# Issuing the copies that fill the first half of the first stack ahead of the others, most of them by the sync engine

**Profile.** The page is one execution under the profiler, slowest core; times in us unless marked ns, Lnnn a source line. Parts: engine busy times, 40 slices in busy tenths (PEclk is TensorE's granted clock), DMA queues, the critical chain, the costliest instruction groups (busy, mean ns, idle before and its releaser), DMA issues.

```text
span 896.9 us, 15354 instructions
## 1 busy us (share of the span) xinstructions
PE 811.7 (91%) x4714; PEld 468.7 (52%) x4715; DVE 586.5 (65%) x1483; ACT 495.2 (55%) x1141; POOL 340.9 (38%) x521
## 2 busy tenths in 40 slices
PE   4689999999999999999999984259999999999994
PEld 2233333433434334334334221149999999999993
DVE  1588878878788788788787833653555555555542
ACT  2237677777767767777776673214444444444441
POOL 1302214514515326136043051133555555555532
PEclk9669999999999999999999998559999999999997
DMA  3603224133222232232241263335665656666640
GB/s 90 146 26 89 54 66 125 65 85 90 95 72 71 96 90 54 95 104 63 67 125 65 106 256 140 122 131 200 210 213 216 212 215 225 219 228 218 218 134 0
DMA packets 62209, 114.25 MB, mean 127 GB/s; under 512 B 9727, under 2 KB 48387, under 8 KB 56003
## 3 DMA queue, kind: packets, MB, share of 16 engines
q1 hardware_dynamic: 55433, 97.57, 33.9%
q0 software_dynamic: 4992, 14.43, 4.4%
q10 hardware_dynamic: 1728, 1.57, 0.8%
HBM read 75.39 MB, written 13.50 MB: 99 GB/s over the span
## 4 chain that ended last, share of the span: by engine, by line
PE 84%; DVE 5%; ACT 5%; issue 2%; DMA 1%; POOL 1%; SPq 0%; ACTq 0%; POOLq 0%; DVEq 0%
PE value_bank L492 14%; PE score_bank L478 12%; PE score_bank L660 12%; PE keyed_bank L485 12%; PE value_bank L669 7%; PE keyed_bank L669 7%; PE misc L433 7%; PE keyed_bank L660 4%; PE misc L442 3%; ACT store L831 3%; DVE row_max L1000 2%; PE misc L452 2%; PE misc L428 1%; PE misc L649 1%; PE misc L457 1%
## 5 line engine op out<-in xcount | busy, mean ns | idle before, releaser
L1000 DVE TENSOR_REDUCE row_max<-score_bank 128x1 f32<-128x512 f32 x512 | 335.2, 680 | 85.1 <-PE score_bank L478 82.0
L831 ACT ACTIVATE store<-keyed_bank 128x512 f32<-128x512 f32 x512 | 293.0, 599 | 152.5 <-PE keyed_bank L485 149.8
L478 PE MATMUL score_bank<-store 96*128 96x512 bf16 x512 | 202.5, 398 | 10.0 <-DMA store<-parts 8.4
L485 PE MATMUL keyed_bank<-store 99*128 99x512 bf16 x512 | 195.0, 383 | 7.3 <-ACT store L831 5.7
L880 ACT ACTIVATE rows<-score_bank,values 128x128 f32<-128x128 f32 x236 | 67.3, 368 | 146.7 <-PE score_bank L660 146.7
L478 PEld LDWEIGHTS score_bank<-store 96*128 96x128 bf16 x512 | 50.1, 98 | 165.4 <-DVE row_max L1000 120.0
L492 PE MATMUL value_bank<-store,values 128*32 128x512 f32 x1024 | 135.8, 604 | 0.1
L660 PEld LDWEIGHTS score_bank<-attn,store 128*128 128x128 f32 x944 | 113.1, 194 | 1.9
L660 PE MATMUL score_bank<-attn,store 128*128 128x128 f32 x944 | 113.2, 277 | 0.0
L485 PEld LDWEIGHTS keyed_bank<-store 99*128 99x128 bf16 x512 | 49.6, 98 | 95.0 <-ACT store L831 67.6
L1285 POOL TENSOR_TENSOR parts<-rest,parts 128x512 bf16<-128x512 f32 x32 | 37.0, 1156 | 110.3 <-ACT parts L795 109.2
(11 more groups left out here) (127 smaller groups left out, 921.4 us busy)
## 6 DMA issues: line engine op xcount, KB each, us to landing
store<-w1t SPq DMA_DIRECT2D x39, 1024.0 KB, 4.8
store<-parts SPq DMA_DIRECT2D x180, 128.0 KB, 2.4
rows_dram<-rows SPq DMA_DIRECT2D x8, 1024.0 KB, 4.5
store<-w2t SPq DMA_DIRECT2D x8, 1024.0 KB, 6.7
values<-pack SPq DMA_DIRECT2D x39, 134.0 KB, 2.1
x_in<-x SPq DMA_DIRECT2D x8, 512.0 KB, 3.5
x_res<-x SPq DMA_DIRECT2D x8, 512.0 KB, 3.5
store<-parts ACTq DMA_DIRECT2D x12, 128.0 KB, 3.8
```

The lines of the kernel that those rows point to most:

```text
L478: nc.tensor.matmul(score_bank[bank][:], QS[0:STACK, par, head, t * P:(t + 1) * P], KS[0:STACK, par, head, :], start=True, stop=True).then_ ...
L485: nc.tensor.matmul(keyed_bank[i % 2][:], KS[0:FULL, par, head, t * P:(t + 1) * P], QS[0:FULL, par, head, :], start=True, stop=True).then_i ...
L831: nc.scalar.activation(probs[:, g % 2, j, c, :], keyed_bank[i % 2][:], ACT.Exp).then_inc(s_exp, 1)
L1000: nc.vector.reduce_max(row_max[:, k, i:i + 1], score_bank[score_place(i)[0]][:], AX).then_inc(s_rowmax, 1)
```

**Timings so far.**

| | us |
|---|---|
| median of 3 runs | 897.73 |
| lowest, highest | 896.47, 898.5 |
| the profiled execution | 899.44 |
| its span | 896.9 |
| TensorE busy in the span | 811.7 (91%) |
| VectorE busy | 586.5 (65%) |
| ScalarE busy | 495.2 (55%) |
| GpSimd busy | 340.9 (38%) |

**Computes.**

```python
x = L0_attn_x                                   # (8, 512, 256)
# attention: q, k, v = layernorm(x) @ W.T, rope on q and k, per head
scores = jnp.einsum('bhqd,bhkd->bhqk', q, k) / np.sqrt(HEAD_DIM)
weights = jax.nn.softmax(scores, axis=-1)
out = jnp.einsum('bhqk,bhkd->bhqd', weights, v)
...
x = x + _layernorm(attn(_layernorm(x)))
x = x + _layernorm(ffn(_layernorm(x)))          # expert = argmax(feats @ centroids.T)
```

**Patch.**

`sp_stack` takes a further argument, the parts to be copied. The sync engine issues the q copies of half 0, then the copies of k's parts 1 and 2 of half 0, then the load of `x_in` for batch 1, then all twelve copies of half 1. ScalarE issues only the three copies of k's part 0 of half 0, inside its loop over the jobs, after job 1's part 0 and job 0's part 1. The number of copies and their sizes are the same.

```diff
-        def sp_stack(sp, b, par, half, kinds=(0, 1)):
+        def sp_stack(sp, b, par, half, kinds=(0, 1), which=range(MAX_PARTS)):
...
             for part, made in enumerate((s_part1, s_part2, s_part3)):
-                for kind in kinds:
+                for kind in kinds if part in which else ():
...
             sp_stack(sp, 0, 0, 0, (0,))
+            sp_stack(sp, 0, 0, 0, (1,), (1, 2))
             sp_load_x(sp, 1)
-            sp_stack(sp, 0, 0, 1, (0,))
+            sp_stack(sp, 0, 0, 1)
             sp_max_rows(sp, 0, 0, 0)
...
                 act_part(act, 0, job, 1 - job % 2)
                 act_part2(act, 0, job - 1)
+                if job == 1:
+                    sp_stack(act, 0, 0, 0, (1,), (0,))
             act_part2(act, 0, 3)
             for pair in range(2):
                 act_values(act, 0, 0, pair, 1 - pair)
-            for half in range(2):
-                sp_stack(act, 0, 0, half, (1,))
```

**Outcome.** New time over old: 0.9971, so close to no change.

| | us |
|---|---|
| kernel before, median of 12 runs beside it | 897.81 (895.75 to 900.18) |
| changed kernel, median of 12 runs | 895.06 (893.3 to 896.91) |
| ratio, 95% interval | 0.9971 (0.9962 to 0.9979) |
| span of the profiled execution, before and after | 896.9 and 892.0 |

The change made the kernel faster by 2.75 us by the medians. The interval of the ratio leaves 1.9 to 3.4 us.

What follows compares the result with a forecast made beforehand. ScalarE's late k copies were taken to bound the row maxima; with x issued at 26.3 us, 5.65 us to use and 1.9 us of statistics, they start 3.3 us earlier. Forecast 897.73 - 3.4 = 894.3 us, range 891.8 to 896.3 us.

Steps and rivals of the forecast that it cites:

- The sum: Whole kernel: 897.73 - 3.4 = 894.3 us, the first row maximum starting 3.3 us earlier; faster by over 0.2% at 0.86.
- issue of the load at 26.3 us: Sync engine: the load of the next x, behind the three k copies, issued near 26.3 us instead of 23.73 us.
- 5.65 us to its use: Load of the next x: 5.65 us from issue to use as before, with twelve copies behind it, to about 31.9 us.
- 1.9 us of statistics: VectorE before the row maxima: statistics and moments of x take 1.9 us, so the first maximum starts near 33.5 us.
- The step from 3.3 to 3.4 us: End of the forecast: first maximum 3.3 us earlier, but 3.4 us subtracted from the kernel's 897.73 us.
- the stack's landing at 28.5 to 29 us: Half 0: its last copy, issued by the sync engine near 26.3 us, lands near 28.5 to 29 us.
- the end of v's projections at 28.5 us: TensorE: projections of v end near 28.5 us, after which scores can start about 7 us earlier than before.
- delay assumed for ScalarE's three issues: ScalarE between jobs 1 and 2: three issues take about 2.0 us, of which about 0.8 us delays the later parts.
- the copies of half 1 would cost nothing: Half 1's copies: needed only at 57 us, so they cost nothing.
- ScalarE's late and slow issuing: Kernel before: ScalarE issues twelve k copies only from 27.75 us, in 8.02 us; half 0's last lands at 36.1 us.
- Nothing is given back: After the row maxima: the rest was expected to shift with them, with little given back.
- The way to slower: TensorE's clock held at half some 10 us more: 5 us lost against 3.3 us won, ending near 899.4 us; slower 0.04.

**Why the prediction was right, and what it told only by half.**

**The sum.** I forecast 894.3 us, 3.4 us below before; measured were 895.06 us and 2.75 us, with 1.9 to 3.4 us by the interval. The main cause of the outcome: in the kernel before, VectorE's row maxima, which bound this stretch, waited until 36.79 us for the last copy of the first half stack. With the change the first scores are ready at 27.44 us and the maxima wait instead for the next x, whose load and statistics let them start at 33.03 us. Taking the statistics out of the way confirmed this: the maxima then started at 28.17 us and the kernel took 892.14 us beside 898.18 us. With the 0.52 us taken off by which this execution had started earlier anyway (its first transposes waited for a load that the change does not touch), the change's gain is 3.24 us, against 3.3 us forecast. That these agree so closely is partly luck. The prediction's own terms, issue of the load at 26.3 us, 5.65 us to its use and 1.9 us of statistics, add up to 33.85 us and not to the 33.5 us that it gave, a gain of 2.9 us. The load was then issued 0.42 us sooner than assumed, counted from the first transpose, and took 0.10 us longer, which brings 33.85 us near the measured 33.55 us (33.03 + 0.52). The step from 3.3 to 3.4 us in the forecast had no term behind it.

**The stack is ready early.** I put the stack's landing at 28.5 to 29 us and the end of v's projections at 28.5 us. The first score ran at 27.44 us, about 1 us sooner. Half of that is the earlier start of the execution, the other half was too much delay assumed for ScalarE's three issues and the parts behind them. It did not matter, as the load of x came last.

**The load of x.** I took its 5.65 us from issue to use over from the kernel before because twelve copies would follow it on its queue; it took 5.75 us (25.36 to 31.11 us). By the times of issue about eight copies followed it before it landed, in either kernel (six by the sync engine and two or three by ScalarE before), so the figure could be carried over. The reason held too: with the copies behind it held back, the load took 3.93 us instead of 5.72 us. That contradicts another step, that the copies of half 1 would cost nothing: with them held the first maximum came 1.4 us sooner, and that kernel took 894.26 us beside 898.01 us, a ratio of 0.9953 (0.9940 to 0.9966) against 0.9971 (0.9962 to 0.9979) for the change; the two intervals just overlap, and the 1.4 us in the trace is the clearer sign. Statistics and moments took 1.92 us against 1.9 us forecast.

**What bound the kernel before was only half told.** The prediction named ScalarE's late and slow issuing (12 issues in 8.02 us) and gave no weight to the 4.88 us that the last urgent copy took to land. With the issue left as late and the q copies of half 1 held back, that copy landed in 2.40 us and the kernel took 895.62 us beside 898.18 us, nearly the gain of the change. With three of the copies issued early and the order otherwise as before, it was 896.50 us beside 898.01 us, and the first maximum came 3.3 us earlier. And with the change's order but ScalarE's three copies issued late, into the twelve of half 1, the last one took 6.74 us to land and the gain was gone: 898.15 us beside 898.18 us. So what sets the landing of an urgent copy here is its issue and the traffic that is issued ahead of and beside it. From 28 to 33 us the transfer engines of the kernel before were fully busy (a share of 1.14, 230 GB/s); with the q copies held the share was 0.64, at 168 GB/s. The Trainium skill says so in general ("DMA: Bandwidth & Descriptors", section "Issuing engines are not separate DMA queues"): transfers started by different engines run on the same 16 DMA engines and interleave. By that rule ScalarE's queue is no way around the sync engine's traffic, and the landings of 2.40, 4.88 and 6.74 us agree with it.

The same section of the Trainium skill says that starting transfers on several engines saves only the sequencer's time, "which is usually small relative to the DMA itself". Here it was not small: a copy of 128 KB takes the sequencer about 0.63 us of issue and lands 2.40 us after its issue when little is in the way, so that by an estimate from these figures the last of twelve in a row is issued some 7 us after the first.

**Nothing is given back.** The last store of the attention phase's rows is issued at 560.0 us instead of 564.6 us, and from there the rest takes 332.0 us instead of 332.3 us. Half 1's copies, now issued up to 33.8 us, were in time.

**The way to slower did not come.** TensorE's clock stayed at half during the maxima as before and rose with the full work behind them; the first matmul at full speed came 3.4 us after the end of the second unit's maxima, against 4.7 us before, in one execution of each; over eight profiles of closely related kernels this distance lay between 3.4 and 5.7 us. The profiled span fell by 4.9 us, more than the medians did. Of that, 0.52 us are the earlier start, 3.36 us the second unit's earlier end, 0.72 us come between there and the last store of rows, where the clock rose 1.3 us sooner (by an estimate worth 0.7 us at half speed), and 0.3 us come after it. The 3.36 us lie just within the 1.9 to 3.4 us that the runs leave for the change. The profiled execution of the kernel before took 899.44 us, 1.6 us above the median, so the medians of twelve runs are the better measure.

**What to carry to other kernels.**

Where a consumer waits for the last of many small transfers, look at both figures of its chain: when that transfer was issued, and how long it took to land compared with the same transfer on idle engines. Here a landing twice as long (4.88 us against 2.40 us) was less urgent traffic in the way, and holding that traffic back was worth about as much as issuing earlier. When a wait is removed, look at what the same engine must do next in program order: here a load for the next batch, which had 5.5 us to spare, became the gate and kept 4.9 of the 8.1 us by which the first maximum could have started earlier, and moving the work that needed it behind the first maxima gave another 3 us or so.

**What the runs showed of the hardware.**

- A copy of 128 KB from one part of the on-chip store to another took 2.40 us from issue to landing with half 1's q copies held, 3.98 and 4.88 us with those six issued before it (for the third and the sixth of ScalarE's copies behind v), and 6.74 us with the sync engine issuing twelve. The load of 512 KB took 3.93 us with nothing issued behind it until it had landed and 5.72 us with twelve copies issued behind it: transfers issued later also slow those issued first.
- From 28 to 33 us the transfers of the changed kernel, the load of x and the sync engine's copies behind it, moved 259 GB/s with the engines fully busy (a share of 1.11). One sequencer that issues 128 KB each 0.65 us asks for about 200 GB/s, by an estimate from these two figures. Where ScalarE alone issued such copies, with half 1's q copies held, the engines were not full in the same window (0.64, 168 GB/s); in the kernel before, with the sync engine's six copies issued until 28.3 us and ScalarE's beside and behind them, they were (1.14, 230 GB/s).
- TensorE ran the three waiting scores at full clock at 27.44 us, then idled for 5.40 us, and did its next scores at half clock. In the kernel whose maxima started at once, scores still ran at 0.39 us each until 32.5 us before they too went to 0.6 us, and its sixteen maxima took 9.85 us, as in the kernel with x loaded first, where all but the first three scores ran at 0.60 us. The time from the end of the maxima to the first matmul at full clock lay between 3.4 and 5.7 us in the eight profiles, with the same order of work in it.
